# One weight block per five batches, tiny norm operations through PSUM, and unread products on TensorE, in a kernel of alignment and routed experts

## The diff under test

Three things change.

W1's eight blocks are loaded with batches 0, 5, 10, 15, 20, 25, 29 and 31 in place of every fourth batch, and the last two count on a semaphore of their own, for which ScalarE waits only when it comes to them.

The reciprocal of the deviation, the refined 1 / std and its square lie in bank 7 of PSUM. A copy of the refined value to SBUF is added per batch, since the normalisation reads it there. What TensorE kept in bank 7 goes to bank 6, and the context's logits of odd and even batches now share bank 6.

TensorE multiplies constants and nobody reads the products: 12 products of 512 columns near the end of the walk, 8 between the path's transposes and the first group's move, and 50 once the second last group's scatters have landed.

```diff
+W1_AT = (0, 5, 10, 15, 20, 25, 29, 31)
...
-        rstd = area(AR, AT)
         rstd_2 = area(B, AT)
         newton = area(AR, AT)
+        rstd, turned, turned_2 = (bank[7][:, n * AR * AT:(n + 1) * AR * AT].rearrange("p (b t) -> p b t", b=AR) for n in range(3))
...
             def load_w1(i, q):
-                if q == 0:
-                    act.dma_start(w1_mem[:, bass.ds((i + 1) * WSLOT, WSLOT)].rearrange("p (c f) -> p c f", c=KD),
-                                  w1[bass.ds(i, 1), :, :].rearrange("e (c p) f -> p (e c) f", p=P)).then_inc(sig["w1_loaded"], 16)
+                if i * AR + q in W1_AT:
+                    e = W1_AT.index(i * AR + q)
+                    act.dma_start(w1_mem[:, (e + 1) * WSLOT:(e + 2) * WSLOT].rearrange("p (c f) -> p c f", c=KD),
+                                  w1[e:e + 1, :, :].rearrange("e (c p) f -> p (e c) f", p=P)).then_inc(sig[f"w1_loaded{int(e >= E - 2)}"], 16)
...
-            act.wait_ge(sig["w1_loaded"], 16 * E)
             for e in range(E):
+                if e in (0, E - 2):
+                    act.wait_ge(sig[f"w1_loaded{int(e > 0)}"], 16 * (E - 2 if e == 0 else 2))
                 weight_squares(e, "w1", e, w1_mem[:, 0:WSLOT])
...
             def newton_apply(i, q):
                 dve.wait_ge(sig["newton_chain"], (i * AR + q) * 3 + 3)
-                ve.scalar_tensor_tensor(out=rstd_2[:, i * AR + q, :], in0=newton[:, q, :], scalar=-3.0, in1=rstd[:, q, :], op0=ALU.add, op1=ALU.mult)\
-                    .then_inc(sig["rstd_ready"], 1)
+                ve.scalar_tensor_tensor(out=turned[:, q, :], in0=newton[:, q, :], scalar=-3.0, in1=rstd[:, q, :], op0=ALU.add, op1=ALU.mult)\
+                    .then_inc(sig["turned_ready"], 1)
+
+            def keep_rstd(i, q):
+                dve.wait_ge(sig["turned_ready"], i * AR + q + 1)
+                ve.tensor_copy(rstd_2[:, i * AR + q, :], turned[:, q, :]).then_inc(sig["rstd_ready"], 1)
...
             def norm_square(i, q):
                 b = i * AR + q
-                after(dve, sig["dist_done"], b - 3)
                 dve.wait_ge(sig["rstd_ready"], b + 1)
-                ve.tensor_tensor(xx[:, q, :], rstd_2[:, b, :], rstd_2[:, b, :], ALU.mult).then_inc(sig["xx_squared"], 1)
+                ve.tensor_tensor(turned_2[:, q, :], turned[:, q, :], rstd_2[:, b, :], ALU.mult).then_inc(sig["xx_squared"], 1)
 
             def norm(i, q):
                 b = i * AR + q
+                after(dve, sig["dist_done"], b - 3)
                 dve.wait_ge(sig["xx_squared"], b + 1)
-                ve.tensor_scalar(xx[:, q, :], xx[:, q, :], -0.25 * D * EPS, float(D), ALU.mult, ALU.add).then_inc(sig["xx_ready"], 1)
+                ve.tensor_scalar(xx[:, q, :], turned_2[:, q, :], -0.25 * D * EPS, float(D), ALU.mult, ALU.add).then_inc(sig["xx_ready"], 1)
...
             def products(i, q):
                 after(pe, sig["d2_ready"], b - 1)
-                after(pe, sig["c_logits_kept"], b - 1)
...
+                after(pe, sig["c_logits_kept"], b)
                 for c in range(KD):
-                    last = te.matmul(bank[6 + u][0:T, 0:E], c_t[:, u, c, 0:T], c_t[:, u, c, W0:TW], start=(c == 0), stop=(c == KD - 1))
+                    last = te.matmul(bank[6][0:T, u * E:(u + 1) * E], c_t[:, u, c, 0:T], c_t[:, u, c, W0:TW], start=(c == 0), stop=(c == KD - 1))
...
+            def keep_busy(to, count):
+                for _ in range(count):
+                    te.matmul(to[:, :], ones_h[:, :], ones_h[:, :].unsqueeze(1).to_broadcast([P, 4, P]), start=True, stop=True)
+
+            pe.wait_ge(sig["block_kept"], NCH * SEG - 3)
+            keep_busy(bank[0], 12)
             pe.wait_ge(sig["path_done"], 1)
...
+            keep_busy(bank[0], 8)
             pe.wait_ge(sig["path_read"], 1)
...
             pe.wait_ge(sig["table_ready"], 1)
             pe.wait_ge(sig["lo_kept"], 2 * E * CHUNKS)
+            pe.wait_ge(sig[f"scattered{(NG - 2) % SETS}"], GT * 16 * len(range((NG - 2) % SETS, NG, SETS)))
+            keep_busy(bank[6], 50)
```

More of the change, by code:

```diff
@@ L576, in keep_rows @@
                 sc.activation(l_rows[:, q, :], bank[4 + u][W0:TW, 0:S], ACT.Copy).then_inc(sig["l_rows_ready"], 1)
-                sc.activation(c_logits[0:T, bass.ds(b, 1), :].rearrange("p b e -> p (b e)"), bank[6 + u][0:T, 0:E], ACT.Copy)\
+                sc.activation(c_logits[0:T, bass.ds(b, 1), :].rearrange("p b e -> p (b e)"), bank[6][0:T, u * E:(u + 1) * E], ACT.Copy)\
                     .then_inc(sig["c_logits_kept"], 1)
@@ L786, in centre_router @@
                     dve.wait_ge(sig["small_t_done"], 1)
-                    ve.tensor_copy(small_t[:, :], bank[7][:, 384:384 + N_SMALL]).then_inc(sig["small_kept"], 1)
+                    ve.tensor_copy(small_t[:, :], bank[6][:, 384:384 + N_SMALL]).then_inc(sig["small_kept"], 1)
                     dve.wait_ge(sig["wr_sum_done"], 1)
@@ L790, in centre_router @@
                         for c in range(KD):
-                            ve.scalar_tensor_tensor(out=c_t[:, u, c, W0:TW], in0=bank[7][:, 0:E], scalar=-1.0 / D, in1=wr[:, c, :],
+                            ve.scalar_tensor_tensor(out=c_t[:, u, c, W0:TW], in0=bank[6][:, 0:E], scalar=-1.0 / D, in1=wr[:, c, :],
                                                     op0=ALU.mult, op1=ALU.add).then_inc(sig["wr_centred"], 1)
@@ L825, in _ @@
             pipeline(dve, B, AR, [(2, invert), (5, square_dist), (2, newton_product), (1, moments), (2, newton_square),
-                                  (5, inverse_root), (2, newton_apply), (0, statistics),
+                                  (5, inverse_root), (2, newton_apply), (0, statistics), (2, keep_rstd),
                                   (2, normalise), (2, norm_square), (2, centre_router), (2, small_terms), (2, norm)], peel=B // AR)
@@ L1170, in _ @@
             for c in range(KD):
-                last = te.matmul(bank[7][:, 0:E], ones_f[:, :], wr[:, c, :], start=(c == 0), stop=(c == KD - 1))
+                last = te.matmul(bank[6][:, 0:E], ones_f[:, :], wr[:, c, :], start=(c == 0), stop=(c == KD - 1))
             last.then_inc(sig["wr_sum_done"], 1)
             pe.wait_ge(sig["ident_made"], 1)
-            te.transpose(bank[7][:, 384:384 + N_SMALL], small_in[:, :], ident[0:N_SMALL, 0:N_SMALL]).then_inc(sig["small_t_done"], 1)
+            te.transpose(bank[6][:, 384:384 + N_SMALL], small_in[:, :], ident[0:N_SMALL, 0:N_SMALL]).then_inc(sig["small_t_done"], 1)
             def turn(i, q):
```

## What the kernel has to compute

```python
def align_one(small, large):                 # 77 x 256, 256 x 256
    D = pairwise_euclidean(small, large)     # 77 x 256
    R = dtw_cost(D)                          # r = d + min(up, left, diagonal), row by row
    i_idx, j_idx, valid = backtrack(R)       # one step after the other, argmin of three
    contrib = small[i_idx] * valid[:, None]
    return zeros(256, 256).at[j_idx].add(contrib)

x = x + vmap(align_one)(ctx, layernorm(x))
xt = layernorm(x).reshape(8192, 256)
idx, gates = argmax and max of softmax(xt @ Wr + br)          # 8 experts
xn = layernorm(xt) * ln_g + ln_b
h = relu(xn @ W1[idx] + b1[idx])             # 256 -> 1024
x = x + gates * (h @ W2[idx] + b2[idx])      # 1024 -> 256
```

## Where the time went without the edit

| what | value |
|---|---|
| time, median of three | 861.62 us |
| profiled execution | 861.18 us, span 859.4 us |
| VectorE busy, 30 to 100 us | 69.38 of 70 us |
| GpSimd busy, 30 to 100 us | 43.26 of 70 us |
| DMA, 30 to 100 us | 0.57 of its engines' time, 171 GB/s |
| VectorE busy, 100 to 200 us | 70.56 of 100 us |
| TensorE busy, 380 to 395 and 395 to 410 us | 0.95 us and nothing |
| TensorE busy, 440 to 600 us | all of it, granted clock 1.00 |

### One profiled run, no edit

How to read it: one execution, slowest core, us unless ns; L and a number is a source line. 1 busy time by engine, 2 the same in 40 slices (tenths; PEclk the granted TensorE clock), 3 DMA queues, 4 the chain that set the end, 5 groups by cost and what they waited for, 6 DMA issues and landing times.

```text
span 859.4 us, 18395 instructions
## 1 busy us (share of the span) xinstructions
PE 668.5 (78%) x5073; PEld 550.0 (64%) x5074; DVE 634.7 (74%) x1880; ACT 429.4 (50%) x929; POOL 278.8 (32%) x429
## 2 busy tenths in 40 slices
PE   4877765008884577850699999999999999999993
PEld 3655554003331266740599998998988898999983
DVE  5899975599998869993467777777777777777762
ACT  2776754766876535430344444444444444444440
POOL 4465553356530005777002222222222221222211
PEclk9999987559998777665699999999999999999997
DMA  4556785631040073786201111111111111111000
GB/s 159 182 170 181 185 183 55 188 126 16 15 124 23 0 223 105 232 267 203 85 27 32 51 51 49 49 49 49 44 38 41 47 48 50 51 51 51 30 10 1
DMA packets 74262, 76.08 MB, mean 89 GB/s; under 512 B 25896, under 2 KB 67821, under 8 KB 73966
## 3 DMA queue, kind: packets, MB, share of 16 engines
q1 hardware_dynamic: 64374, 49.74, 21.2%
q0 software_dynamic: 6944, 17.01, 5.7%
q10 hardware_dynamic: 2880, 8.55, 3.2%
HBM read 52.16 MB, written 23.22 MB: 88 GB/s over the span
## 4 chain that ended last, share of the span: by engine, by line
PE 53%; DVE 22%; POOL 10%; issue 6%; DMA 6%; SPq 1%; ACT 1%; DVEq 0%; POOLq 0%; ACTq 0%
PE bank L1318 8%; PE bank L1319 8%; PE bank L1320 8%; PE bank L1337 8%; PE bank L1336 8%; PE bank L1335 8%; POOL sorted_rows L524 7%; DVE work L952 4%; DVE work L876 3%; DMA w_mem<-in_x 3%; POOL work L507 2%; PE bank L1302 2%; DVE w_mem L808 2%; DMA work<-w_mem 2%; DVE w_mem L741 1%
## 5 line engine op out<-in xcount | busy, mean ns | idle before, releaser
L721 ACT ACTIVATE work<-bank,b_s,relu_scale 128x256 f32<-128x256 f32 x312 | 159.3, 561 | 202.6 <-PE bank L1320 198.1
L533 POOL DMA_INDIRECT out<-work x78 | 86.2, 1105 | 355.9 <-DVE work L1158 335.3
L1318 PE MATMUL bank<-work,w_mem 128*128 128x256 f16 x624 | 171.1, 274 | 1.0 <-DVE work L1131 1.0
L1319 PE MATMUL bank<-work,w_mem 128*128 128x256 f16 x624 | 171.1, 274 | 0.0
L1320 PE MATMUL bank<-work,w_mem 128*128 128x256 f16 x624 | 171.1, 274 | 0.0
L1337 PE MATMUL bank<-w_mem 128*128 x624 | 170.1, 273 | 0.0
L1335 PE MATMUL bank<-w_mem 128*128 x624 | 170.1, 273 | 0.0
L1336 PE MATMUL bank<-w_mem 128*128 x624 | 170.1, 273 | 0.0
L1141 DVE CAST w_mem<-work 128x512 f16<-128x512 f32 x156 | 66.3, 425 | 117.3 <-ACT work L721 115.9
L1143 DVE TENSOR_TENSOR w_mem<-work,w_mem 128x512 f16<-128x512 f32 x156 | 108.0, 692 | 5.4
L1236 PE MATMUL bank<-w_mem,diag 128*128 128x512 f32 x128 | 69.4, 624 | 21.4 <-ACT w_mem L622 10.5
(11 more groups left out here) (215 smaller groups left out, 1240.8 us busy)
## 6 DMA issues: line engine op xcount, KB each, us to landing
work<-sorted_rows SPq DMA_DIRECT2D x39, 260.0 KB, 2.6
w_mem<-in_x SPq DMA_DIRECT2D x32, 256.0 KB, 3.2
w_mem<-in_L_ffn_W ACTq DMA_DIRECT2D x8, 1024.0 KB, 7.3
w_mem<-in_L_ffn_W SPq DMA_DIRECT2D x8, 1024.0 KB, 9.7
work<-in_x SPq DMA_DIRECT2D x6, 1024.0 KB, 6.6
w_mem<-in_ctx SPq DMA_DIRECT2D x32, 77.0 KB
b_all<-in_ctx SPq DMA_DIRECT2D x8, 308.0 KB
sorted_rows<-pad_rows SPq DMA_DIRECT2D x9, 260.0 KB, 3.2
```

The lines of the kernel that those rows point to most:

```text
L533: gp.indirect_dma_start(out_rows, bass.IndirectOffsetOnAxis(ap=tile_in[:, q, t, C_ID:C_ID + 1].bitcast(I32), axis=0), y_o[:, q % OUTS, t, ...
L721: last = sc.activation(h_f[:, j, (c % 2) * TR:(c % 2 + 1) * TR], bank[1 + j][:, (c % 2) * TR:(c % 2 + 1) * TR], ACT.Relu, bias=b1_s[:, bas ...
L1318: te.matmul(to, hi, x_hi[:, u, d, :], start=(d == 0), stop=False)
L1319: te.matmul(to, hi, x_lo[:, u, d, :], start=False, stop=False)
```

## Expected

The prediction took VectorE to set the batches' pace (busy 69.38 of 70 us between 30 and 100 us) and loads of x to bound the chain from 100 us. Savings of 13 + 2.5 + 3 = 18.5 us gave 843 us, range 832 to 856.

## On the chip

New time over old: 0.9932, so faster.

The changed kernel took 853.70 us (median of 20 runs, 846.39 to 857.39) and the kernel before 859.88 us (median of 20 runs, 855.79 to 864.06). The ratio is 0.9932, 95% interval 0.9914 to 0.9950: 6.2 us faster, a third of the forecast gain of 18.5 us, and near the upper end of the range of 832 to 856 us. The profiled execution took 854.38 us, span 852.6 us, against 861.18 and 859.4 us.

The account below looks back on a forecast made before the run.

Parts of the forecast that it names:

- the first term: Pipeline over batches: 0.55 us saved per batch over the 25 or so batches at VectorE's pace, about 13 us.
- Three tiny operations come down to some 158 ns each: VectorE's two-column operations of 469, 446 and 360 ns, moved to PSUM, each reach 158 ns: 0.80 us less per batch.
- The normalisations inherit part of the waits: Per batch on VectorE: big normalisations take over some waits, the added copy costs some 0.15 us; 0.55 of 0.80 us kept.
- 25 batches run at VectorE's pace: Pipeline up to 100 us: VectorE sets the pace, so 25 or so batches keep the saving, about 13 us.
- the thinner W1 pays for the heavier load on the DMA engines: From 100 us on: thinner W1 loads should about pay for the same bytes arriving in less time; counted as nothing.
- Behind batch 25 a faster VectorE buys nothing: From 100 us on the chain goes through loads of x of 8.70 and 9.35 us; no gain counted.
- The first group's move gains 2.5 us: At 306 us: TensorE fed beforehand runs the move at full clock, bringing 65 scatters forward by about 2.5 us.
- The warm start of the last loop is worth 3 us: Last loop, clock 0.55 at 420 to 423 us: 50 unread products beforehand save about 3 us.
- the rival that the prediction named: Waits move whole to normalisations, last W1 block delays stores 5 us, unread products delay transposes: about 864 us; slower had 0.04.

## Looking back

### Why the prediction was wrong

The measured gain was 6.2 us (859.88 to 853.70 us, ratio 0.9932, interval 0.9914 to 0.9950), where 18.5 us were forecast: 13 us from the pipeline over batches, 2.5 us from the first group's move and 3 us from the last loop. The main cause of the shortfall is the first term: at the batches' faster pace loads of x came late beside two of the three 1 MB blocks of W1 issued between batches 8 and 25, and behind the first of them TensorE ran at half clock for about 10 us. With W1's loads in the kernel, batches 8 to 25 took 63.0 us against 65.65 before; with W1's loads taken out of the same changed kernel they took 57.8 and 57.6 us.

- **Three tiny operations come down to some 158 ns each.** Right. They went from 469, 446 and 360 ns to 160, 153 and 144 ns, 0.82 us per batch in place of the forecast 0.80. That they had waited for GpSimd is borne out by the trace of before: up to 29 us they took 0.14 to 0.17 us, and 0.5 to 0.74 us for the most part once GpSimd worked on distances, from 29.50 us on. Not every tiny operation waited: a product of the same size with both inputs in SBUF (`norm_square`) took 0.143 to 0.158 us throughout. In a kernel where GpSimd filled SBUF with zeros at 11 us, one normalisation of VectorE took 12.27 us. The Trainium skill, "SBUF — State Buffer", section "Terms", says that VectorE and GpSimd contend for one pair of SBUF ports, which the winner holds alone until its instruction ends. The trace agrees that the loser stands still, but there it stood over several fills of 1.82 us each, not over one instruction.
- **The normalisations inherit part of the waits, and 0.55 us per batch are left.** Right in kind, a little too much. The normalisation went from 454 to 590 ns, two per batch, 0.27 us, and the copy costs 0.14 us. Undisturbed, with W1 left out, 17 batches took 57.8 us in place of 65.65, 0.46 us per batch in place of 0.55. Over 25 batches 0.55 us would be 13.75 us, which the prediction gave as about 13.
- **25 batches run at VectorE's pace, and the loads of x cost nothing up to there; behind, the thinner W1 pays for the heavier load on the DMA engines.** This is the step that failed. The price of late loads was put at nothing. Before, VectorE waited for no load of x from batch 2 to batch 26. After, it waited for those of batches 13, 23 and 28, each issued 2.4 us behind a block of W1 (the first at 41.95 behind 39.56 us), and landing took 6.5, 6.0 and 11.2 us where the median is 3.6 (the third also had the first loads of the cost table beside it, issued at 96.06 and 99.14 us). The block issued at 61.83 us made none late. VectorE itself lost only 1.37 us of idle time at the first, but TensorE stood idle for 1.97 us, its products went from 1.08 to 2.00 us, and the batches stood 5.25 us apart in place of 3.14, with a granted clock of 0.50 from 52 to 60 us. Behind the second late load the clock stayed at 1.00. From batch 12 to 20, with the first late load, the changed kernel took 31.7 us and 27.4 with W1 left out; from batch 22 to 25, with the second, 11.3 and 10.0 us. The Trainium skill, "TensorE: Matmul & The Clock Gate", section "HAM oscillation — how this bites in real kernels", describes a wait for a DMA that sends TensorE back to half clock; the trace agrees at the late loads of batches 13 and 28, not at that of batch 23. The mean load before, 0.57 of the DMA engines' time, hides that a block and a load of x meet in one moment.
- **What the parts were worth.** With the norms in PSUM alone the kernel took 856.46 us against 860.26 (ratio 0.9971, interval 0.9947 to 0.9995), 3.8 us for the 13. With W1 left out of both, the norms in PSUM were worth 858.68 - 850.70 = 8.0 us by the medians, 6.2 us by the means, from ten and four runs. The stage times are the firmer sign: between batches 8 and 25 the norms in PSUM saved 7.8 to 8.0 us without W1's loads and 2.1 to 3.9 with them. With W1 put back to every fourth batch, the changed kernel took 854.64 us, ratio 0.9940 to before against 0.9932: the new schedule moved the late loads and is worth nothing that was measured.
- **Behind batch 25 a faster VectorE buys nothing.** Right: from batch 25 to 31 the changed kernel took 28.6 us and the kernel before 28.5; without W1 it was 25.3 us with the norms in PSUM and 24.6 with the norms in SBUF. That the thinner W1 costs nothing there does not hold: its loads cost 3 to 4 us. Here loads of the cost table join those of x. In the changed kernel the lead fell from 6.4 us at batch 31 to 4.6 us at the full table. A store of distances took 4.4 us to land and SyncE waited for it, with W1's last block issued at 125.95 us, 1.9 us ahead of the store. That this block caused the loss is not shown, and two traces speak against it as the whole cause: the same schedule of W1 took 32.6 us over this stage in another kernel, as much as the 32.5 before, and with no W1 and the zeroing done early it took 34.5, where the changed kernel took 34.3.
- **A gain that I had not counted** lies at the pipeline's start: batch 8 was reached at 29.53 us in place of 33.38, most of it at batches 5 and 6, which came 4.1 and 3.1 us behind their predecessors in place of 5.1 and 5.0. TensorE's clock rose one batch earlier: the four products of a batch took 2.01 us at 19.50 us before, and 1.08 us at 18.33 us after. The kernel with the norms in PSUM alone shows the same 4.2 and 3.1 us, and the one with them in SBUF and W1 left out 5.1 and 4.9; why the clock rises earlier stays open. So of the 4.6 us up to the full table 3.9 came before batch 8.
- **The first group's move gains 2.5 us.** Right: 6.19 us became 3.69 us, all of it at full clock, and the 64 scatters behind it moved with it. The unread products do not secure it, though: of six traces with the 12 and 8 of them five have 3.69 us, and that of the kernel with W1 at every fourth batch has 5.38.
- **The warm start of the last loop is worth 3 us.** Wrong in size: 0.9 us (444.7 to 443.9 us from the first transpose to the end; two traces without the warm start have 444.7 and 445.0, five with it 443.8 to 443.9). The unread products ended at 408.04 us; idle times of 0.72, 0.72 and 1.07 us and light transposes followed, and the clock fell back at 412.5 us, in the middle of the first tile, for 3.4 us. With 53 products ahead of the loop and 3 and 5 more in the gaps behind its first transposes the clock stayed at 1.00 and the loop took 442.4 us, 2.3 us less than before.
- **The sum.** In the profiled pair: 4.6 us up to the full table, 0.7 lost between it and the first distances (there 12 of the unread products held up the path's transposes by 0.9 us, a part of the rival that the prediction named), 2.5 from the first group's preparation and move, 0.4 lost in the scatters and 0.9 in the loop, 6.8 us in all.

### What to carry to other kernels

Before counting a faster engine's saving over all the steps, ask at each transfer that feeds it how much lead is left at the new pace, and which large transfer can stand in front of it in one moment: here 1 MB blocks on another queue, harmless up to batch 26 at 3.87 us per batch, cost half to three quarters of the saving between batches 8 and 25 at 3.4 (7.8 us without them, 2.1 to 3.9 with them). A late transfer costs far more when TensorE's clock falls behind it: 4.2 us over eight batches where it fell, 1.3 us where it did not. And a warm-up of TensorE has to reach up to the first dense product, gaps between light transposes included, and must end before work that the chain waits for.

### What the runs showed of the hardware that was not expected

- Fills of SBUF by GpSimd (eight of 128 x 2048 float32, 1.82 us each, 14.02 us together) can hold an operation of VectorE until the last of them ends, not only for one of the eight: one normalisation took 12.27 us, and in two other kernels an operation of 0.42 us took 13.91 us. They do not hold every operation: in the 1.9 us before that normalisation the batch statistics and some ten small operations ran beside the fills in their usual time. Work that is moved to an idle GpSimd is not free for VectorE.
- After 12.7 us of gapless products TensorE still went to half clock 4.5 us after their end, although products had been running again for 0.7 us at that moment (411.85 to 412.5 us).
- Executions of one kernel spread by several us: the changed kernel's twenty lie between 846.39 and 857.39 us. That the late loads cause it is not shown, for the kernel without W1 and with the norms in SBUF spreads from 852.47 to 860.88. So a profiled execution's stage times hold to some microseconds only, and the differences above that rest on one trace are given as what that trace shows.
